# Four layer biases as matrix products of two rows, and another order of the first pass

## What was changed

The bias is kept also as two rows of 128 (`bias_row`), got by a transposition on PE of the two bias columns, and is added into `cen` by one more product per half: two partitions of weights against a 2x2 identity, repeated along the 128 tokens of each block. So `cen` holds the bias already, and ACT's squares and DVE's normalisation are each one instruction of 256 columns per half. In the first pass `combine_weights` of the second pair is spread around layers 0 and 1 in another order, DVE prepares layers 2 and 3 behind layer 1's normalisation, and the biases 2 and 3 are formed inside layer 2 and ahead of layer 3.

```diff
+BIAS_COLUMN, BIAS_ROW = (1, 2, 5, 7), (3, 4, 6, 8)
...
+        bias_row = sb("bias_row", [KT, LAYERS, P])
...
-            def norm_squares(n, half, bias=None):
+            def norm_squares(n, half):
...
-                if bias is None:
-                    nc.scalar.activation(sq[:, :, tok[half]], cen[half], ACT.Square).then_inc(sq_done, 1)
-                else:
-                    for m in range(KT):
-                        last = nc.scalar.activation(sq[:, m, tok[half]], cen[half][:, m, :], ACT.Square,
-                                                    bias=bias[:, m:m + 1])
-                    last.then_inc(sq_done, 1)
+                nc.scalar.activation(sq[:, :, tok[half]], cen[half], ACT.Square).then_inc(sq_done, 1)
...
                 for layer in range(LAYERS):
-                    if r == 0:
-                        act.wait_ge(bias_done, layer + 1)
-                    norm(N_PRE[r] + 1 + layer, bias4[:, layer, :])
+                    norm(N_PRE[r] + 1 + layer)
...
             def centred_bias(layer):
-                dve.wait_ge(bias_mm, layer + 1)
+                dve.wait_ge(bias_mm, BIAS_COLUMN[layer])
                 nc.vector.tensor_copy(bias4[:, layer, :], bank[2 + layer % 2][:, 0:KT]).then_inc(bias_done, 1)
+
+            def transposed_bias(layer):
+                dve.wait_ge(bias_mm, BIAS_ROW[layer])
+                nc.vector.tensor_copy(bias_row[:, layer, :], bank[2 + layer % 2][0:KT, 256:384]).then_inc(bias_done, 1)
...
-                for layer in range(LAYERS):
+                    for step in (centred_bias, transposed_bias):
+                        step(0)
+                        step(1)
+                for layer in range(LAYERS - 1):
+                    norm(n0 + 1 + layer)
                     if r == 0 and layer == 1:
                         entangled_weights(1)
                         centre_layer(2)
                         raw_biases(1)
+                        centred_bias(2)
+                        transposed_bias(2)
                         centre_layer(3)
-                    if r == 0 and layer in (0, 2):
-                        centred_bias(layer)
-                        centred_bias(layer + 1)
-                    if layer < LAYERS - 1:
-                        norm(n0 + 1 + layer, bias=bias4[:, layer, :])
+                        centred_bias(3)
+                        transposed_bias(3)
...
+            def weighted(half, layer):
+
+                for m in range(KT):
+                    for k in range(KT):
+                        mm(cen[half][:, m, :], w4[:, layer, k, P * m:P * m + P], hT[:, k, tok[half]],
+                           start=(m == 0 and k == 0), stop=False, skip_group_check=True)
+
+            def biased(half, layer):
+
+                pe.wait_ge(bias_done, BIAS_ROW[layer])
+                mm(cen[half], bias_row[:, layer, :], ident[0:KT, 0:KT].unsqueeze(2).broadcast_to([KT, KT, HALF]),
+                   start=False, stop=True, skip_group_check=True).then_inc(cen_done, 1)
...
+            def transpose_bias(layer):
+                pe.wait_ge(bias_done, BIAS_COLUMN[layer])
+                nc.tensor.transpose(bank[2 + layer % 2][0:KT, 256:384], bias4[:, layer, :], ident[:, :]).then_inc(bias_mm, 1)
...
                     combine_bias(0)
                     combine_bias(1)
-                    combine_weights(1, 0, low)
+                    transpose_bias(0)
+                    transpose_bias(1)
                 for layer in range(LAYERS):
                     n = n0 + 1 + layer
+                    if r == 0 and layer == 3:
+                        combine_bias(3)
+                        transpose_bias(3)
                     if r == 0:
                         pe.wait_ge(w4_done, (2, 2, 3, 4)[layer])
+                    late = r == 0 and layer == 2
                     for half in range(2):
...
-                        norm_center(half, w4[:, layer], hT)
+                        weighted(half, layer)
+                        if not late:
+                            biased(half, layer)
+                    if late:
+                        combine_bias(2)
+                        transpose_bias(2)
+                        for half in range(2):
+                            biased(half, layer)
+                    if r == 0 and layer == 0:
+                        combine_weights(1, 0, low)
+                    if r == 0 and layer == 1:
+                        combine_weights(1, 1, low)
+                    for half in range(2):
+                        norm_variance(n, half)
                     if r == 0 and layer == 0:
                         combine_weights(1, 0, high)
                     if r == 0 and layer == 1:
+                        combine_weights(1, 1, high)
                         project_bias(1)
-                    for half in range(2):
-                        norm_variance(n, half)
-                    if r == 0 and layer == 0:
-                        combine_weights(1, 1, range(EXPAND))
-                    if r == 0 and layer == 1:
-                        combine_bias(2)
-                        combine_bias(3)
```

More of the change, by code:

```diff
@@ L562, in norm_rstd, with norm @@
                 nc.scalar.activation(rstd[:, tok[half]], rstd[:, tok[half]], ACT.Exp, scale=-0.5).then_inc(rstd_done, 1)
-            def norm(n, bias=None, halves=(0, 1), **kw):
+            def norm(n, halves=(0, 1), **kw):
                 for half in halves:
-                    norm_squares(n, half, bias)
+                    norm_squares(n, half)
                 for half in halves:
@@ L871, in link, with normalise @@
                 dve.wait_ge(path_step, steps[0])
-            def normalise(n, half, dst, bias=None, gain=None):
+            def normalise(n, half, dst, gain=None):
                 dve.wait_ge(rstd_done, unit(n, half) + 1)
                 t = tok[half]
-                if bias is None and gain is None:
+                if gain is None:
                     return nc.vector.tensor_tensor(dst[:, :, t], cen[half],
@@ L880, in normalise @@
                 for m in range(KT):
-                    scalar, op = (bias[:, m:m + 1], ALU.add) if gain is None else (gain[:, m:m + 1], ALU.mult)
-                    last = nc.vector.scalar_tensor_tensor(dst[:, m, t], cen[half][:, m, :], scalar, rstd[:, t],
-                                                          op, ALU.mult)
+                    last = nc.vector.scalar_tensor_tensor(dst[:, m, t], cen[half][:, m, :], gain[:, m:m + 1], rstd[:, t],
+                                                          ALU.mult, ALU.mult)
                 return last
@@ L984, in ffn0_dve @@
                         raw_biases(1)
+                        centred_bias(2)
+                        transposed_bias(2)
                         centre_layer(3)
-                    if r == 0 and layer in (0, 2):
-                        centred_bias(layer)
-                        centred_bias(layer + 1)
-                    if layer < LAYERS - 1:
-                        norm(n0 + 1 + layer, bias=bias4[:, layer, :])
+                        centred_bias(3)
+                        transposed_bias(3)
                 dve.wait_ge(xb_done, r + 1)
                 for half in range(2):
-                    normalise(n0 + LAYERS, half, hT, bias=bias4[:, LAYERS - 1, :]).then_inc(z_done, 1)
+                    normalise(n0 + LAYERS, half, hT).then_inc(z_done, 1)
                     dve.wait_ge(z_done, 2 * r + half + 1)
@@ L1344, in project_bias @@
                 if l > 0:
-                    pe.wait_ge(bias_done, 2)
+                    pe.wait_ge(bias_done, BIAS_ROW[1])
                 column_products(bank[2], [(ent_pw[:, l, k, :], ent_b[:, l, k:k + 1]) for k in range(EXPAND)]).then_inc(ebias_done, 1)
```

## What the kernel has to compute

```python
def _L0_ffn_ref(x, amp_w, amp_b, ph_w, ph_b, ent_w, ent_b, ent_pw, ent_pb, path_w, path_b, phase, ln3_g, ln3_b, ln4_g, ln4_b):
    amp = jax.nn.sigmoid(x @ amp_w + amp_b)
    ph = jnp.tanh(x @ ph_w + ph_b) * math.pi
    h = (jnp.cos(ph) + jnp.sin(ph)) * amp
    for l in range(L):                                   # L = 2
        e = h @ ent_w[l] + ent_b[l]
        ent = e @ ent_pw[l] + ent_pb[l]
        h = _layer_norm(h + ent, ln3_g[l], ln3_b[l])
        t = jnp.einsum('bsd,pdf->pbsf', h, path_w[l]) + path_b[l][:, None, None, :]
        mod = jnp.cos(phase[l]) + jnp.sin(phase[l])
        interf = jnp.sum(t * mod[:, None, None, :], axis=0)
        h = _layer_norm(h + interf, ln4_g[l], ln4_b[l])
    return h
```

## Baseline

| what | value |
|---|---|
| time, median of 3 runs | 426.45 us (425.92 to 429.97) |
| time of the profiled execution | 422.44 us |
| span of its slowest core (core 0), by the profile | 420.7 us |
| spans of the eight cores | 410.8 to 420.7 us |
| busy share of the span: PE, weight loads, DVE, ACT, POOL | 82%, 68%, 52%, 45%, 27% |
| mean granted PE clock of core 0 | 0.903 |
| layers of the first pass, start of layer 0's products to the end of the last `x` update | 30.7 to 58.3 us |
| layers of the second pass, by the chain of waits | 340.1 to 357.0 us |

### Profiler output for the unedited kernel

The page is one execution under the profiler, slowest core; times in us unless marked ns, Lnnn a source line. Parts: engine busy times, 40 slices in busy tenths (PEclk is TensorE's granted clock), DMA queues, the critical chain, the costliest instruction groups (busy, mean ns, idle before and its releaser), DMA issues.

```text
span 420.7 us, 13491 instructions; the slowest of 8 cores (410.8 to 420.7 us)
## 1 busy us (share of the span) xinstructions
PE 346.9 (82%) x6056; PEld 287.0 (68%) x6056; DVE 220.1 (52%) x446; ACT 190.9 (45%) x368; POOL 115.1 (27%) x147
## 2 busy tenths in 40 slices
PE   4979879849987998889998889855987877897777
PEld 4869768647765776567676577544765766786677
DVE  0662534789973779931879832757223224112511
ACT  2702445978746196362195371300135475413521
POOL 0114012044464235361344451426620000000100
PEclk9979889969999999887999888965599989999959
DMA  8993003970002600001200001800000000000000
GB/s 218 261 312 124 3 1 60 378 265 3 5 5 73 231 4 3 3 3 23 81 2 5 3 2 30 323 4 5 3 2 0 2 0 0 2 0 0 2 0 14
DMA packets 6425, 25.78 MB, mean 61 GB/s; under 512 B 2384, under 2 KB 2912, under 8 KB 4960
## 3 DMA queue, kind: packets, MB, share of 16 engines
q1 hardware_dynamic: 6368, 24.92, 18.4%
HBM read 24.77 MB, written 0.15 MB: 59 GB/s over the span
## 4 chain that ended last, share of the span: by engine, by line
PE 51%; DVE 20%; ACT 18%; DMA 4%; issue 4%; SPq 2%; POOL 1%; DVEq 0%; ACTq 0%
DVE arena L1023 8%; PE psB L1304 7%; PE psA L1737 5%; DMA arena<-ent_wT_dram 4%; PE psA L1525 4%; DVE arena L1115 4%; PE psB L1724 2%; PE psA L1327 2%; PE psA L1450 2%; PE psB L1557 2%; ACT L539 2%; PE psB L1653 2%; PE psB L1311 2%; PE psA L1443 2%; PE psB L1590 2%
## 5 line engine op out<-in xcount | busy, mean ns | idle before, releaser
L468 POOL TENSOR_TENSOR arena<-arena 128x512 f32<-128x512 f32 (+1 forms) x28 | 31.3, 1117 | 99.1 <-PE psB L1549 82.2
L1023 DVE SCALAR_TENSOR_TENSOR arena<-psA,par,arena 128x255 f32<-128x255 f32 (+2 forms) x120 | 47.9, 470 | 0.0
L1115 DVE TENSOR_TENSOR arena<-arena 128x1024 f32<-128x1024 f32 (+1 forms) x28 | 41.3, 1477 | 0.1
L1436 PE MATMUL psA<-hT,slots 128*128 128x256 f32 x160 | 39.5, 391 | 1.0 <-DVE arena L1066 0.7
L1436 PEld LDWEIGHTS psA<-hT,slots 128*128 128x128 f32 x160 | 28.9, 189 | 5.3 <-DVE arena L1066 0.8
L728 ACT ACTIVATE arena<-psB 128x128 f32<-128x128 f32 (+2 forms) x24 | 8.3, 347 | 40.9 <-PE psB L1574 31.5
L882 DVE SCALAR_TENSOR_TENSOR hT<-psB,bias,rstd 128x128 f32<-128x128 f32 x32 | 9.6, 346 | 28.1 <-ACT rstd L562 28.1
L1549 PEld LDWEIGHTS psB<-arena 128*32 128x32 f32 x1280 | 14.6, 119 | 12.8 <-issue 5.7
L1574 PEld LDWEIGHTS psB<-arena 32*32 32x32 f32 x1024 | 12.1, 119 | 16.0 <-DVE arena L1091 8.6
L1549 PE MATMUL psB<-arena 128*32 128x32 f32 x1280 | 17.3, 208 | 6.9 <-DVE arena L1057 3.8
L1304 PE MATMUL psB<-hT,w 128*128 128x128 f32 x128 | 19.5, 312 | 4.2 <-DVE hT L882 2.4
(11 more groups left out here) (234 smaller groups left out, 774.0 us busy)
## 6 DMA issues: line engine op xcount, KB each, us to landing
slots<-head_w_dram SPq DMA_DIRECT2D x4, 2048.0 KB, 13.1
arena<-ent_pw_dram SPq DMA_DIRECT2D x2, 1024.0 KB, 13.1
arena<-ent_wT_dram SPq DMA_DIRECT2D x2, 1024.0 KB, 15.2
arena<-beta_rows SPq DMA_DIRECT2D x4, 512.0 KB, 6.7
wo_slot<-wo_dram SPq DMA_DIRECT2D x4, 512.0 KB, 6.0
slots<-w_gu_dram SPq DMA_DIRECT2D x1, 2048.0 KB, 11.2
w_at<-w_at_dram SPq DMA_DIRECT2D x1, 1280.0 KB, 15.6
arena<-path_w_dram SPq DMA_DIRECT2D x2, 512.0 KB, 17.0
```

Source lines behind the costliest of these rows:

```text
L468: nc.gpsimd.tensor_tensor(ks, ks, dsel.broadcast_to(list(ks.shape)), ALU.mult).then_inc(ks_done, 1)
L1023: ins = nc.vector.scalar_tensor_tensor(y[:, shift:], src[:, 0:T - shift], w, y[:, shift:], ALU.mult, ALU.add)
L1115: nc.vector.tensor_tensor(kp, kp, dm, ALU.mult).then_inc(upd_done, 1)
L1436: last = mm(of_head(dst, g), slot[:, off + DH * k:off + DH * k + DH], hT[:, k, :], start=(k == 0), stop=(k == KT - 1))
```

## Timing with the edit

Change in run time: +4.9%.

The changed kernel took 445.88 us (median, 444.69 to 449.38) beside 426.19 us for the kernel before: a ratio of 1.0492, 95% interval 1.0409 to 1.0575 (the quotient of the two medians is 1.046). It is slower by 19.7 us.

What follows compares the result with a forecast made beforehand. The prediction took each layer as one chain with PE's products on it at full length, 2.08 of about 4.03 us. It summed 426.45 + 2.2 (second pass) + 5 (first pass) to 433.5 us, range 429 to 438.

Steps and rivals of the forecast that it cites:

- Direction: Whole kernel: slower by over 1% chance 0.75, within 1% 0.19, faster by over 1% 0.06.
- The normalisation falls from 0.62 to 0.44 us, and the variance takes the place of the squares: Each layer's chain: normalisation 0.62 to 0.44 us; behind the last product, 0.46 us of variance replaces 0.62 us of squares.
- A bias product is 0.45 us, so a layer grows by 0.55 us and the second pass by 2.2 us: Layer chain: two bias products add 0.90 us of PE; net about +0.55 us a layer, +2.2 us in second pass.
- The first pass loses about 5 us, PE "may run at the half clock": First pass: longer layers and new waits, less an earlier start, about +5 us; idling PE may run at half clock.
- The late combination and the round trips: First pass: last combination 40.3 to 46.3 us, layer 2 begins 48.7 not 46.57; bias waits about 1.2 and 1.5 us.
- Layer 0 starts some 2 us earlier: First pass start: half a combination no longer stands ahead of layer 0, so it can start some 2 us earlier.
- The sum: Whole kernel: 426.45 + 2.2 (second pass) + 5 (first pass), given as 433.5 us, range 429 to 438.
- The strongest way to the other side: First pass at full clock, layer 0's early start kept, bias products hidden in waits: 425 us; no separate chance given.

## Afterwards

### Why the prediction was right in its sign and wrong in its size

The change made the kernel 19.7 us slower, and the main cause is that the bias products use weights of two partitions. With 126 partitions of zeros added to those weights and the rest as it was, the time fell from 445.88 us to 427.88 and 430.30 us (431.6 us in an earlier round), from 1.0492 to 1.0101 of the kernel before. Two things hang on the shape: the weights behind a two-partition product aren't loaded under it, and the first pass stays at the half clock for 19.8 to 30.3 us, where with 128 partitions it does so for 0 to 6.5 us.

The forecast was +7 us (2.2 in the second pass, 5 in the first). Two of its terms were mis-sized: the price of a bias product, and the first pass, where the half clock was given no price. The first pass is the larger miss, 18.1 us against 5.

- *Direction.* Slower was given a chance of 0.75. The chain that the forecast used for a layer of the second pass is the chain that was found: both halves' products, variance, Ln, Exp, normalisation.
- *The normalisation falls from 0.62 to 0.44 us, and the variance takes the place of the squares.* Right: the chain after shows 0.44 us and the variance behind PE's products. With 128 partitions the variance has the 0.46 us of the forecast; with two it has 0.66 us, where it follows a bias product.
- *A bias product is 0.45 us, so a layer grows by 0.55 us and the second pass by 2.2 us.* This is the first step that failed. The price was taken from products of the same columns but 128 partitions, and for that shape it is right: with 128 partitions PE's part of a layer grew from 2.08 to 2.93 us (0.43 us a product), the layer from 4.03 to 4.63 us, the second pass from 26.7 to 28.4 us. With two partitions PE's part is 3.51 us (0.72 us a product), the layer 5.40 us, the second pass 31.1 us: 4.5 us instead of 2.2. The load itself isn't slower: the median of the bias weights' loads is 184 ns with two partitions and 192 ns with 128. The Trainium skill ("TensorE: Matmul & The Clock Gate", LDWEIGHTS) says that a load's time goes by columns and not by the contraction; the trace agrees, with these two numbers. Another section of the page in the Trainium skill, "The mechanism" of row and column tiling, lists from traces that a load overlaps matmuls in flight only when their row groups differ. The trace doesn't agree with that: a 128-partition load went under a 128-partition product (0.22 us behind its start), and the measurement decides; the same section also names a background weight buffer as a place for early loads, and no trace here shows where a load goes. Behind a two-partition product the same load waited 0.62 us.
- *The first pass loses about 5 us, PE "may run at the half clock".* Right in kind, and far too small: the first pass went from 24.3 to 42.3 us. This is the step that failed most. The half clock was named, but the waits and the longer layers that were named beside it, less the earlier start of layer 0, already add up to the 5 us, so it entered the sum at nothing. In the changed kernel it began at 48 to 58 us of the span on every core and lasted 17.1 to 23.9 us, to behind the first pass; seven cores had 6.8 to 12.1 us of it inside layer 0 as well. On the profiled core layers 2 and 3 took 11.5 and 9.5 us at 0.54 and 0.50; with 128 partitions 8.1 and 5.4 us at 1.00. In all, the 128 partitions took 10.4 us off the first pass (42.3 to 31.9 us); layer 1, at full clock in both, gained only 0.7 us. If the shorter products gave as much in each of the four layers, they account for some 3 us, and the other 7 us are clock (an estimate from these rows).
- *The late combination and the round trips.* The forecast had the last combination of weights end later, behind layer 1, and layers 2 and 3 wait for biases that go back and forth between PE and DVE. The places of these waits were right, and DVE's way from the combination to the weights was 2.4 us as forecast. The last combination ended at 47.3 us (forecast 46.3) and layer 2 began at 49.75 us (forecast 48.7) on the profiled core, but that these times are so near is luck: the forecast started from the latest core of the kernel before and left out the half clock in layer 0. By the median of the cores layer 2 began 7.8 us later than before (43.5 to 51.3 us) and not 2.1; with 128 partitions it was 2.4 us (45.9). From layer 2's last weighted product to its first bias product it took 2.0 us (forecast 1.2), and layer 2's normalisation stood 2.0 us behind its first Exp (forecast 1.5), both at the half clock. With the new order of weights and layers alone, and the biases as in the kernel before, the first pass was 7.6 us longer (24.3 to 31.9), with the half clock in layers 2 and 3 (0.55 and 0.57 on one core); with products of 128 partitions present the same order lengthened it by 3.7 us (28.2 to 31.9). Which of its waits bring the half clock is not shown. The kernel's times resolve neither figure: the new order alone took 426.6 us in one execution, and with 128 partitions the ratio is 1.0101 in either order.
- *Layer 0 starts some 2 us earlier.* The median of the cores is 29.1 us before and 28.5 us after: 0.6 us. The forecast had read the one core that started latest.
- *The sum.* Its terms give 433.65 us, not 433.5; nothing hangs on that.
- *The strongest way to the other side*, full clock throughout and bias products hidden in waits (425 us): neither came. Even with 128 partitions and the order of weights and layers of the kernel before, it took 1.0101 of the time before.

What stays open is which trait of the two-partition product holds the clock down, the few rows of the array in use or the pauses for the weights behind it; no run here separates them.

### What to carry to other kernels

Price a product by rows of its own shape, partitions too: 256 columns cost 0.43 us on the chain with 128 partitions and 0.72 us with two, so that padding the weights with zeros made the product cheaper. Before PE takes over work from engines that have slack, ask what ended the wait there: the squares and the second half of the normalisation saved about 0.25 us a layer, and even the cheap bias products put 0.85 us on the engine that bounds it. Where PE waits between layers, look at the granted clock of the stretches around it, since the stretch at half clock was the largest single part of the loss here.

### What the runs showed that was not expected

- With two-partition bias products in the order of the kernel before, in one and the same execution, one core left the half clock after 3.4 us and another stayed in it for 23.9 us; their layers 2 and 3 took 13.0 and 18.2 us.
- A product with more of the array in use, doing the same sum with zeros, brought the full clock: layer 3 had 0.50 on every core with two partitions, and with 128 it had no half clock on three cores and 3.4 us of it on five.
- The order alone, with no product added, brought the half clock to layers 2 and 3 too: 0.55 and 0.57 on core 3, where the kernel before had 1.00 (40.8 to 50.0 us). Cores 2 to 5 had 10.2 to 13.7 us of it in these layers, the kernel before 0 to 5.6 us. With bias products of 128 partitions added, which is more work for PE, the same order had at most 3.4 us there.
